# A recurrence step with low-weight and high-weight matmuls in alternation

### Which function is being tuned?

```python
# x: (32, 512, 512); cond: (32, 512); weights 512 x 512
ys = cond / sqrt(512)
d = rsqrt(einsum('bi,io->bo', ys * ys, weight * weight) + 1e-8)
x = x + einsum('bsi,io->bso', x * ys[:, None, :], weight) * d[:, None, :]   # layer 0
xw = einsum('ntd,dh->nth', x, Wx) + b                                       # layer 1
h = cond
for t in range(512):
    h = tanh(xw[:, t] + h @ Wh)
    hs[:, t] = h
out = x + hs
```

### Which lines change?

The step's low-weight matmuls for the state's first half (chunks 0 and 1) stay in front. The low-weight matmuls for the state's second half (chunks 2 and 3) are issued in turn with the high-weight matmuls for its first half. The wait for the low part of the first half stands ahead of these pairs. The high-weight matmuls for the second half end the step. The number and shapes of the matmuls are the same.

```diff
-                def cross(half, ks):
+                def cross(half, m, k):
+                    mm(rec_ps[half][:, m % 2, 1, 0:B], wh_lo[:, k, cols(m)], h_parts[:, k, 0, :],
+                       start=(m % 2 == 0 and k == 0), stop=False, skip_group_check=True)
+
+                def high(half, m, k):
+                    return mm(rec_ps[half][:, m % 2, :, 0:B], wh_hi[:, k, cols(m)], h_parts[:, k, :, :],
+                              start=False, stop=(m % 2 == 1 and k == FC - 1), skip_group_check=True)
+
+                def cross_early(half):
                     for m in range(FC)[HALVES[half]]:
-                        for k in ks:
-                            mm(rec_ps[half][:, m % 2, 1, 0:B], wh_lo[:, k, cols(m)], h_parts[:, k, 0, :],
-                               start=(m % 2 == 0 and k == 0), stop=False, skip_group_check=True)
+                        for k in (0, 1):
+                            cross(half, m, k)
...
-                cross(0, (0, 1))
+                cross_early(0)
...
-                cross(1, (0, 1))
+                cross_early(1)
                 if not i_is(n, 0):
                     pe.wait_ge(h_hi_ready[1], n)
-                cross(0, (2, 3))
-                cross(1, (2, 3))
-                for k_half in range(2):
-                    if not i_is(n, 0):
-                        pe.wait_ge(h_lo_ready[k_half], n)
-                    for half in range(2):
-                        for m in range(FC)[HALVES[half]]:
-                            for k in range(FC)[HALVES[k_half]]:
-                                last = mm(rec_ps[half][:, m % 2, :, 0:B], wh_hi[:, k, cols(m)], h_parts[:, k, :, :],
-                                          start=False, stop=(m % 2 == 1 and k == FC - 1), skip_group_check=True)
-                        if k_half:
-                            last.then_inc(rec_done[half], 1)
+                    pe.wait_ge(h_lo_ready[0], n)
+                for half in range(2):
+                    for m in range(FC)[HALVES[half]]:
+                        for k in (0, 1):
+                            cross(half, m, k + 2)
+                            high(half, m, k)
+                if not i_is(n, 0):
+                    pe.wait_ge(h_lo_ready[1], n)
+                for half in range(2):
+                    for m in range(FC)[HALVES[half]]:
+                        for k in (2, 3):
+                            last = high(half, m, k)
+                    last.then_inc(rec_done[half], 1)
```

### What does the profiler show before the change?

How to read it: one execution, slowest core, us unless ns; L and a number is a source line. 1 busy time by engine, 2 the same in 40 slices (tenths; PEclk the granted TensorE clock), 3 DMA queues, 4 the chain that set the end, 5 groups by cost and what they waited for, 6 DMA issues and landing times.

```text
span 1157.3 us, 48677 instructions
## 1 busy us (share of the span) xinstructions
PE 1142.8 (99%) x19684; PEld 762.3 (66%) x19684; DVE 1027.5 (89%) x4427; ACT 750.1 (65%) x2855; POOL 610.2 (53%) x518
## 2 busy tenths in 40 slices
PE   8899999999999999999999999999999999999997
PEld 5566666666666666666666666666666666666664
DVE  7989898998988998998998989989988998998887
ACT  7776666666666666666666666666666666666542
POOL 2475555455555455555455555555565555565420
PEclk9999999999999999999999999999999999999999
DMA  9223323223323223323222323212323212311111
GB/s 206 53 58 75 75 57 75 56 45 70 76 57 75 55 46 70 75 58 75 61 44 67 75 58 75 65 44 62 76 62 71 68 45 58 75 27 32 39 39 38
DMA packets 140192, 73.45 MB, mean 63 GB/s; under 512 B 7232, under 2 KB 138432, under 8 KB 139968
## 3 DMA queue, kind: packets, MB, share of 16 engines
q1 hardware_dynamic: 139040, 70.22, 27.4%
q10 hardware_dynamic: 928, 0.13, 0.1%
HBM read 36.77 MB, written 33.55 MB: 61 GB/s over the span
## 4 chain that ended last, share of the span: by engine, by line
PE 94%; DVE 3%; ACT 1%; issue 1%; DMA 0%; SPq 0%; DVEq 0%; ACTq 0%
PE rec_ps L1233 21%; PE mm_ps L1107 18%; PE mm_ps L1109 18%; PE mm_ps L1108 18%; PE rec_ps L1211 18%; PE mm_ps L1185 1%; DVE pre_hi L790 1%; DMA x_rows<-in_x_dram 0%; ACT h_parts L932 0%; DVE pre L798 0%; SPq L304 0%; DVE x L572 0%; DVE mm_ps L747 0%; ACT wh_hi L986 0%; ACT abs_out L902 0%
## 5 line engine op out<-in xcount | busy, mean ns | idle before, releaser
L932 ACT ACTIVATE h_parts<-pre 128x64 f16<-128x64 f32 x1024 | 253.8, 248 | 387.3 <-DVE pre L798 387.1
L1211 PEld LDWEIGHTS rec_ps<-h_parts,wh_lo 128*128 128x128 f16 x8192 | 278.6, 96 | 127.8 <-ACT h_parts L932 16.0
L1233 PE MATMUL rec_ps<-h_parts,wh_hi 128*128 128x64 f16 x8192 | 320.8, 192 | 0.3 <-issue 0.3
L790 DVE SCALAR_TENSOR_TENSOR pre_hi<-rec_ps,downs,xw 128x64 f32<-128x64 f32 x1022 | 242.9, 279 | 87.2 <-PE rec_ps L1233 77.8
L1211 PE MATMUL rec_ps<-h_parts,wh_lo 128*128 128x32 f16 x8192 | 285.8, 176 | 1.3 <-ACT h_parts L932 0.2
L1233 PEld LDWEIGHTS rec_ps<-h_parts,wh_hi 128*128 128x128 f16 x8192 | 270.0, 97 | 0.4 <-issue 0.4
L807 DVE TENSOR_TENSOR h_parts<-h_ps,h_parts 128x64 f16<-128x64 f32 x1022 | 218.7, 216 | 29.2 <-ACT h_ps L933 5.2
L798 DVE SCALAR_TENSOR_TENSOR pre<-rec_ps,downs,pre_hi 128x64 f32<-128x64 f32 x1022 | 238.3, 275 | 0.0
L351 POOL TENSOR_TENSOR xs<-x_t,ys_unit 128x512 f32<-128x512 f32 x120 | 152.6, 1272 | 146.4 <-ACT x_t L913 146.4
L357 POOL TENSOR_TENSOR xs_lo<-xs,xs_hi 128x512 f16<-128x512 f32 x124 | 143.4, 1158 | 152.5 <-ACT xs_hi L892 152.4
L370 POOL TENSOR_TENSOR x_lo<-x,x_hi 128x512 f16<-128x512 f32 x128 | 148.4, 1159 | 129.3 <-ACT x_hi L920 129.3
(11 more groups left out here) (138 smaller groups left out, 1056.7 us busy)
## 6 DMA issues: line engine op xcount, KB each, us to landing
out_dram<-y_rows SPq DMA_DIRECT2D x252, 128.0 KB, 2.4
x_rows<-in_x_dram SPq DMA_DIRECT2D x124, 256.0 KB, 5.2
x_rows<-in_x_dram SPq DMA_DIRECT2D x8, 128.0 KB, 3.8
w_raw<-in_L_cond_weight_dram SPq DMA_DIRECT2D x8, 128.0 KB, 4.6
wx_raw<-in_L_cond_Wx_dram SPq DMA_DIRECT2D x4, 256.0 KB, 7.1
wh_raw<-in_L_cond_Wh_dram SPq DMA_DIRECT2D x4, 256.0 KB, 9.9
out_dram<-y_rows SPq DMA_DIRECT2D x4, 64.0 KB, 1.7
out_dram<-y_rows SPq DMA_DIRECT2D x6, 32.0 KB, 1.6
```

The costliest lines, as they stand in the source:

```text
L790: v.scalar_tensor_tensor(out=pre_hi[:, HALVES[half]], in0=rec_ps[half][:, :, 0, 0:B], scalar=first_down[:] if i_is(n, 0) else wh_down, in1 ...
L932: a.activation(h_parts[:, HALVES[half], 0, :], pre[:, HALVES[half]], ACT.Tanh).then_inc(h_hi_ready[half], 1)
L1211: mm(rec_ps[half][:, m % 2, 1, 0:B], wh_lo[:, k, cols(m)], h_parts[:, k, 0, :], start=(m % 2 == 0 and k == 0), stop=False, skip_group_chec ...
L1233: last = mm(rec_ps[half][:, m % 2, :, 0:B], wh_hi[:, k, cols(m)], h_parts[:, k, :, :], start=False, stop=(m % 2 == 1 and k == FC - 1), ski ...
```

### How long did it take before?

| | |
|---|---|
| median time of 3 runs | 1159.12 us |
| profiled execution: its time, its span | 1159.15 us, 1157.3 us |
| TensorE busy (PE) | 1142.8 us, 99% |
| weight loads busy (PEld) | 762.3 us, 66% |
| VectorE busy (DVE) | 1027.5 us, 89% |
| ScalarE busy (ACT) | 750.1 us, 65% |
| low-weight matmul of the recurrence, L1211, x8192 | mean 176 ns, busy 285.8 us |
| high-weight matmul of the recurrence, L1233, x8192 | mean 192 ns, busy 320.8 us |
| subtraction that gives the state's low part, L807, x1022 | mean 216 ns |
| product matmul, L1107 to L1109 | mean 379 to 380 ns |
| share of PE in the chain that ended last | 94% |

### What did the forecast say?

TensorE was taken to bound the kernel, with no gain from the alternation; late VectorE values cost 10 us over 512 steps and 1 us more in the last block, 11 us of waits. Forecast 1169 us, range 1158 to 1179.

### What happened to the run time?

Slower: a run takes 4.1% more time than it did.

The kernel after takes 1206.47 us (median of 4 runs, 1205.87 to 1207.11), the kernel before 1159.13 us beside it: a ratio of 1.0407, interval 1.0394 to 1.0421, or 47.3 us more. Over 512 steps of the recurrence that is 0.092 us a step.

A forecast was written before the change was run, and what follows sets the result against it.

The forecast's parts named there:

- No gain from the alternation: In the recurrence step's pairs: a low-high pair costs 25 + 29 = 54 ns, as before, if only one load runs ahead.
- The strongest rival that the prediction named: In the eight pairs: loads run further ahead, 50 ns a pair, 16 us saved, end near 1154 us; chance of faster 0.14.
- VectorE late in some steps: At the moved wait: about six of 16 steps late by 0.02 to 0.09 us, 10 us over 512 steps.
- The hand-over of 0.05 us from the subtraction to TensorE: At the moved wait: about 0.05 us from VectorE's end to TensorE, read from ScalarE's end and the load's start.
- "no wait" in the early steps: At the moved wait, step at 503: value there at 503.23, before it is needed at 503.27, so nothing lost.

### Why was the prediction wrong: the two waits ahead of one matmul?

The prediction was 1169 us, 10 us more than before; its terms add up to 11 us. The change made the kernel 47.3 us slower (1206.47 against 1159.13). The cause is the wait for the low part of the state's first half, moved from behind 16 low-weight matmuls to behind 8; with that wait moved alone, and the matmuls in their old order, the kernel took 1205.42 us. The loss has two parts. With all of the change in place, but the two waits that now meet ahead of the ninth matmul set one matmul apart, it took 1172.71 us. So 13.6 us of the loss is lateness of the value (1172.71 against 1159.06 beside it, with up to 1 us of the alternation's own in it), and 33.8 us, the larger part, comes from the two waits standing ahead of one matmul.

- **No gain from the alternation: right.** The prediction took a pair of a low- and a high-weight matmul at 25 + 29 = 54 ns, as before. Seven pairs take 0.38 us in the trace after, 54 ns each. With the pairs kept, and their high-weight matmuls fed from a constant so that nothing had to be waited for, the kernel took 1160.15 us. The strongest rival that the prediction named, weight loads that run further ahead, so that a pair costs two loads, 50 ns, and the kernel ends near 1154 us, did not come about. In the trace after, a weight load starts 0.02 to 0.03 us ahead of its own matmul, while the matmul before is under way. The Trainium skill, page "TensorE: Matmul & The Clock Gate", section "Architectural detail: the array is 16× 32×32, not 1× 128×128", says that TensorE's queue can pull weight loads ahead of matmuls still running. The trace agrees as far as one load goes.
- **VectorE late in some steps: right, and nearly the right size.** About six steps of sixteen were to lose 0.02 to 0.09 us, 11 us in all with 0.08 us a step in the last block. With one wait to a matmul this part measures 13.6 us; 175 of 480 steps stop, and in the last block the ninth matmul starts 0.375 us into the step where it was 0.293 before.
- **The hand-over of 0.05 us from the subtraction to TensorE, and with it "no wait" in the early steps: this step failed.** The prediction took 0.05 us from the subtraction's end until TensorE goes on, and by that the value was to be there 0.04 us before it was needed in the early steps. The 0.05 us was read from a place where one wait stands ahead of a matmul, from ScalarE's end to the start of the weight load. With one wait it is right: with the two waits set apart, a load at which TensorE had stopped started 0.052 to 0.055 us after the subtraction's end, and its matmul, in 172 of 175 such steps, 0.056 to 0.058. In the changed kernel two waits stand ahead of the ninth matmul; the load starts 0.115 us and the matmul 0.146 us after the subtraction's end, in early and late steps alike. So the early steps stop as well: in 308 of the 480 steps between the first and the last block the ninth matmul comes 0.266 us into the step in place of 0.204. In the 172 late ones it comes at 0.343 where one wait gives 0.251. That is 0.06 us in each early step and 0.09 in each late one, together 35 us, near the 33.8 measured.
- **Not seen at all: the second wait.** The page after has 49188 instructions, 511 more than the 48677 before: one a step after the first. Setting the waits apart takes the 511 away. Adding a wait already met ahead of another in a kernel that had them apart put the 511 in and cost 25 us (1192.14 against 1167.00). But the same added wait where both were met in time cost nothing (1159.39 us). In the trace the 511 are EVENT_SEMAPHORE instructions of TensorE's sequencer, each with a record of 51 ns. In the changed kernel this instruction holds the wait for the late value: it starts 0.039 us after the subtraction's end, and the weight load starts 0.025 us after it has ended. A load that holds the wait itself starts 0.052 us after the subtraction's end. Where the second wait was free, its instruction started 0.39 us ahead of the matmul. So, in these runs, it costs only where TensorE stops at it. The Trainium skill, page "Perfetto Trace Analysis", section "Sequencer-only Instruction (DRAIN, etc)", has the sequencer itself sit in the wait of an instruction that it executes alone, and fetch the next one only afterwards. The trace agrees: the load behind that instruction nowhere starts before its record has ended. Whether the loss would go if the met wait were the separate instruction and the late one stayed with the load is not shown; the two waits in the other order were not tried.

### What carries over to other kernels?

Before moving a wait earlier on the engine that sets the pace, look whether another wait already stands there: give each wait an instruction of its own, even one matmul of 25 ns apart, since that alone was worth 33.8 us here. Compare the instruction count with the kernel before; a difference of one a step (511) was the sign, and the trace lists the extra ones by line (EVENT_SEMAPHORE, 51 ns each). And on an engine whose records overlap, look for a stop in the distance between starts, or in how many instructions fit in a window (16861 against 17584), not in its busy share, which stayed at 99%.

### What was not expected of the hardware?

Where TensorE had stopped, the matmul behind one wait started 0.056 to 0.058 us after the end of the VectorE operation that it waited for in most steps, and behind two waits, one of them met long before, 0.146 us after it. The second wait was free (1159.39 against 1159.01 us) where both were met in time. The time falls steeply with the place of the wait: 1205.42 us after 8 low-weight matmuls, 1167.00 after 9, 1162.46 after 10, 1159.95 after 12 (this one with four of the pairs). But the first of these has two waits ahead of one matmul and the others one: with two waits after 9 it is 1192.14, so the step of one matmul is worth 13.3 us and the second wait 25.1.
